# Scores on two 64-row halves of the array, and probs times v for two key tiles at a time

**Profiler page.** The page is one execution under the profiler, slowest core; times in us unless marked ns, Lnnn a source line. Parts: engine busy times, 40 slices in busy tenths (PEclk is TensorE's granted clock), DMA queues, the critical chain, the costliest instruction groups (busy, mean ns, idle before and its releaser), DMA issues.

```text
span 1120.1 us, 21007 instructions
## 1 busy us (share of the span) xinstructions
PE 1045.8 (93%) x7136; PEld 667.8 (60%) x7136; DVE 748.7 (67%) x1474; ACT 536.1 (48%) x661; POOL 86.5 (8%) x144
## 2 busy tenths in 40 slices
PE   5999489499999999999999999999999999989998
PEld 4788377355545545555554554554555554879997
DVE  5544157378858878876887887887788886843433
ACT  2344132256646656654665665665566667221111
POOL 6300002200000100010010010000001010100000
PEclk8999779699969999996999999999899999989999
DMA  4665526201000110110110111011010102000001
GB/s 169 203 205 177 169 84 238 77 24 32 29 29 28 55 36 27 38 46 18 40 42 29 37 50 32 27 47 42 26 39 30 31 14 80 13 1 20 19 0 39
DMA packets 45625, 65.41 MB, mean 58 GB/s; under 512 B 9572, under 2 KB 27620, under 8 KB 45560
## 3 DMA queue, kind: packets, MB, share of 16 engines
q1 hardware_dynamic: 45560, 64.70, 18.2%
HBM read 49.20 MB, written 13.11 MB: 56 GB/s over the span
## 4 chain that ended last, share of the span: by engine, by line
PE 86%; DVE 5%; DMA 3%; issue 3%; SPq 1%; ACT 1%; DVEq 0%; ACTq 0%
PE psum L894 23%; PE psum L919 21%; PE psum L91 20%; PE psum L907 17%; DMA tok<-in_ctx_dram 2%; PE psum L319 2%; DVE piece_max L1022 2%; DVE tok L520 1%; DMA qs<-max_lo 1%; SPq L807 1%; PE psum L887 1%; SPq L798 0%; DVE stats L512 0%; DVE tokTlo L470 0%; PE psum L370 0%
## 5 line engine op out<-in xcount | busy, mean ns | idle before, releaser
L1022 DVE TENSOR_REDUCE piece_max<-psum 128x1 f32<-128x402 f32 x1024 | 554.6, 571 | 173.6 <-PE psum L894 160.8
L987 ACT ACTIVATE probs<-psum 128x1024 f32<-128x1024 f32 (+1 forms) x416 | 425.6, 1023 | 309.1 <-PE psum L907 309.1
L894 PE MATMUL psum<-ks,qs 96*128 96x402 f32 x1024 | 379.5, 400 | 13.5 <-DVE piece_max L1022 13.1
L894 PEld LDWEIGHTS psum<-ks,qs 96*128 96x128 f32 x1024 | 184.1, 194 | 199.6 <-DVE piece_max L1022 122.0
L907 PE MATMUL psum<-qs,ks 98*128 98x512 f32 (+1 forms) x832 | 270.8, 407 | 15.4 <-DMA qs<-max_lo 15.4
L919 PE MATMUL psum<-probs,vg 128*32 128x256 f32 (+1 forms) x3328 | 273.1, 401 | 0.8 <-ACT probs L987 0.5
L907 PEld LDWEIGHTS psum<-qs,ks 98*128 98x128 f32 (+1 forms) x832 | 156.7, 193 | 24.4 <-issue 22.9
L919 PEld LDWEIGHTS psum<-probs,vg 128*32 128x32 f32 (+1 forms) x3328 | 66.5, 109 | 135.6 <-issue 124.8
L470 DVE TENSOR_TENSOR tokTlo<-psum,tokThi 128x512 fp32r<-128x512 f32 (+1 forms) x60 | 38.2, 668 | 47.8 <-ACT tokThi L395 47.4
L740 POOL COPY vg<-v 128x192 f32 (+1 forms) x64 | 15.3, 269 | 652.7 <-PE psum L919 652.7
L1453 DVE SCALAR_TENSOR_TENSOR gated<-tanh,psum 128x256 f32<-128x256 f32 x28 | 11.8, 421 | 72.1 <-ACT tanh L1427 72.1
(11 more groups left out here) (151 smaller groups left out, 743.8 us busy)
## 6 DMA issues: line engine op xcount, KB each, us to landing
ks<-k_parts SPq DMA_DIRECT2D x64, 200.1 KB
tok<-in_ctx_dram SPq DMA_DIRECT2D x12, 1024.0 KB, 5.5
qs<-q_parts SPq DMA_DIRECT2D x128, 64.0 KB
k_parts<-outhi SPq DMA_DIRECT2D x12, 256.0 KB, 2.2
k_parts<-outlo SPq DMA_DIRECT2D x12, 256.0 KB, 2.7
tok<-in_x_dram SPq DMA_DIRECT2D x2, 1024.0 KB, 5.4
q_parts<-outhi SPq DMA_DIRECT2D x8, 256.0 KB, 2.6
q_parts<-outlo SPq DMA_DIRECT2D x8, 256.0 KB, 2.8
```

The lines of the kernel that those rows point to most:

```text
L894: pe.matmul(bank[:, 0:PIECE], qs[i % FOUR][0:MROW, P * j:P * (j + 1)], ks[i % FOUR][0:MROW, STARTS[piece]:STARTS[piece] + PIECE], start=Tr ...
L987: nc.scalar.activation(probs[s % FOUR][0:keys(t), :], score_bank[s % 2][0:keys(t), :], ACT.Exp, scale=HD ** -0.5).then_inc(probs_ready, 1)
L1022: nc.vector.tensor_reduce(piece_max[i % 2][:, step:step + 1], bank[:, 0:PIECE], AX.X, ALU.max).then_inc(rows_free, 1)
```

**Timings so far.**

| engine, line | busy us | count |
|---|---|---|
| TensorE matmuls, all | 1045.8 | 7136 |
| TensorE row pieces (L894) | 379.5 | 1024 |
| TensorE scores (L907) | 270.8 | 832 |
| TensorE probs times v (L919) | 273.1 | 3328 |
| VectorE, all | 748.7 | 1474 |
| VectorE maxima of row pieces (L1022) | 554.6 | 1024 |
| ScalarE exponentials (L987) | 425.6 | 416 |

**Computes.**

```python
q = (query @ Wq).reshape(b, sq, 32, 16).transpose(0, 2, 1, 3)
k = (key @ Wk).reshape(b, sk, 8, 16).transpose(0, 2, 1, 3)
v = (value @ Wv).reshape(b, sk, 8, 16).transpose(0, 2, 1, 3)
k, v = jnp.repeat(k, 4, axis=1), jnp.repeat(v, 4, axis=1)
scores = jnp.einsum('bhqd,bhkd->bhqk', q, k) * 16 ** -0.5
probs = jax.nn.softmax(scores, axis=-1)
out = jnp.einsum('bhqk,bhkd->bhqd', probs, v)
```

**Modification.** Each operand now holds three 16-row parts (k: high, high, low; q: high, low, high) and two maximum rows, 50 rows in all, once from partition 0 and once from partition 64. The first half of the query columns lies in the lower copy of q and the second half in the upper, so each score matmul and each row piece uses one half of the array's rows, and consecutive ones use different halves. The loads of a group go from six to ten, the stores of its maxima from two to four. In a slot all row pieces now follow the scores directly, and in every second slot probs times v of the two tiles before follow them.

```diff
-ZROW, MROW = 64, 96
-SROWS = MROW + 2
+KROWS = 3 * HD
+SROWS = KROWS + 2
+HALF = QC // 2
+ROWS = 64
...
+    def piece_of(step):
+
+        j, piece = divmod(step // 2, PIECES)
+        return j, piece, step % 2
...
     def load(sp, h, i):
...
+        for half in range(2):
+            at = ROWS * half
+            for row, part, n in ((0, 0, 2), (2 * HD, 1, 1)):
+                sp.dma_start(ks[i][at + row:at + row + n * HD, :].bitcast(F32),
+                             k.k_dram[part, bass.ds(HD * g, HD), :].partition_broadcast(n)
+                             ).then_inc(loaded[i], 16)
+            for row, part in ((0, 0), (HD, 1), (2 * HD, 0)):
+                src = k.q_dram[part, bass.ds(REP * HD * g + HALF // S * HD * half, HALF // S * HD), :]
+                sp.dma_start(qs[i][at + row:at + row + HD, :].bitcast(F32).rearrange("d (h q) -> d h q", q=S),
+                             src.rearrange("(h d) q -> d h q", d=HD)).then_inc(loaded[i], 16)
...
-        j, piece = divmod(step, PIECES)
-        pe.matmul(bank[:, 0:PIECE], qs[i % FOUR][0:MROW, P * j:P * (j + 1)],
-                  ks[i % FOUR][0:MROW, STARTS[piece]:STARTS[piece] + PIECE],
+        j, piece, half = piece_of(step)
+        rows = slice(ROWS * half, ROWS * half + KROWS)
+        pe.matmul(bank[:, 0:PIECE], qs[i % FOUR][rows, P * j:P * (j + 1)],
+                  ks[i % FOUR][rows, STARTS[piece]:STARTS[piece] + PIECE],
                   start=True, stop=True).then_inc(rows_ready, 1)
...
             s = TILES * i + t
+            if s >= 2:
+                pe.wait_ge(probs_ready, TILES * FOUR * h + s - 1)
             for half in range(2):
                 mm = pe.matmul(score_bank[s % 2][0:keys(t), 512 * half:512 * (half + 1)],
-                               ks[i % FOUR][0:SROWS, P * t:P * t + keys(t)],
-                               qs[i % FOUR][0:SROWS, 512 * half:512 * (half + 1)], start=True, stop=True)
+                               ks[i % FOUR][ROWS * half:ROWS * half + SROWS, P * t:P * t + keys(t)],
+                               qs[i % FOUR][ROWS * half:ROWS * half + SROWS, :], start=True, stop=True)
...
             scores(h, i, t)
             steps = row_steps(FOUR * h + i, i, t, last)
-            for g, ii, step in steps[:1]:
+            for g, ii, step in steps:
                 rows_step(g, ii, step, last and ii == FOUR - 1)
-            p_v(h, *divmod(TILES * i + t - 1, TILES))
-            for g, ii, step in steps[1:]:
-                rows_step(g, ii, step, last and ii == FOUR - 1)
+            s = TILES * i + t
+            if s % 2 == 0:
+                p_v(h, *divmod(s - 2, TILES))
+                p_v(h, *divmod(s - 1, TILES))
```

More of the change, by code:

```diff
@@ L63 @@
 AT_WT = AT_XN + 32 * KB
+AT_PROBS = AT_WORK + 44672
 AT_GATE = 181 * KB
@@ L577, in operands @@
         ks[i] = sb(f"ks{i}", [P, SK], F32R)
-        qs[i] = sb(f"qs{i}", [P, QC], F32R)
+        qs[i] = sb(f"qs{i}", [P, HALF], F32R)
     operands(0)
@@ L586, in attend @@
     assert base[0] - k_base(nc) <= AT_EARLY_END
-    assert base[0] - k_base(nc) >= AT_RES
     operands(2)
-    assert base[0] - k_base(nc) >= AT_XN
+    assert base[0] - k_base(nc) <= AT_XN
+    base[0] = k_base(nc) + AT_XN
     operands(3)
+    base[0] = k_base(nc) + AT_PROBS
     vg = [sb(f"vg{i}", [P, TILES, 2 * HD], F32) for i in range(2)]
@@ L633, in attend @@
     TURNS = GROUPS // FOUR
+    LOADS = 16 * 10
     MOVES = 16 * (REP + 1)
-    FIXED = 3 * FOUR + 4
+    FIXED = 2 * FOUR + 4
     AHEAD = TILES + 6
@@ L720, in fix_rows @@
     def fix_rows(pool, i):
[L721 to L724, removed]
+        for low in (32, 96):
+            nc.gpsimd.memset(ks[i][low:low + 32, :].bitcast(F32), 1.0).then_inc(fixed_rows, 1)
+        pool.wait_ge(fixed_rows, 2 * (i + 1))
     def gpsimd(pool):
@@ L791, in load @@
         g = FOUR * h + i
[L792 to L799, removed]
+        if isinstance(h, int) and h == 0:
+            sp.wait_ge(fixed_rows, 2 * (i + 1))
+        for half in range(2):
[8 more added lines that the diff above has]
+                             src.rearrange("(h d) q -> d h q", d=HD)).then_inc(loaded[i], 16)
     def sync(sp):
@@ L805, in put_max @@
             for n, src in enumerate((max_hi, max_lo)):
-                row = MROW + n
-                sp.dma_start(qs[i % FOUR][row:row + 1, :].bitcast(F32).rearrange("o (j q) -> o j q", j=NQ),
-                             src[i % 2][:].bitcast(F32)).then_inc(max_loaded[i % FOUR], 16)
+                for half in range(2):
+                    row = ROWS * half + KROWS + n
+                    sp.dma_start(qs[i % FOUR][row:row + 1, :].bitcast(F32).rearrange("o (j q) -> o j q", q=P),
+                                 src[i % 2][NQ // 2 * half:NQ // 2 * (half + 1), :].bitcast(F32)
+                                 ).then_inc(max_loaded[i % FOUR], 16)
         def put_pv(h, i):
@@ L888, in rows_step_pe @@
             return
-        if isinstance(g, int) and g < 2 and step == 0:
-            pe.wait_ge(fixed_rows, 3 * (g + 1))
         if step == 0:
-            pe.wait_ge(loaded[i % FOUR], 24 * (g - i % FOUR) + 96)
-        j, piece = divmod(step, PIECES)
-        pe.matmul(bank[:, 0:PIECE], qs[i % FOUR][0:MROW, P * j:P * (j + 1)],
-                  ks[i % FOUR][0:MROW, STARTS[piece]:STARTS[piece] + PIECE],
+            pe.wait_ge(loaded[i % FOUR], LOADS * (g // FOUR + 1) if isinstance(g, int)
+                       else LOADS // FOUR * (g - i % FOUR) + LOADS)
+        j, piece, half = piece_of(step)
+        rows = slice(ROWS * half, ROWS * half + KROWS)
+        pe.matmul(bank[:, 0:PIECE], qs[i % FOUR][rows, P * j:P * (j + 1)],
+                  ks[i % FOUR][rows, STARTS[piece]:STARTS[piece] + PIECE],
                   start=True, stop=True).then_inc(rows_ready, 1)
@@ L903, in scores @@
             if t == 0:
-                pe.wait_ge(max_loaded[i % FOUR], 32 * (h + i // FOUR + 1))
+                pe.wait_ge(max_loaded[i % FOUR], 64 * (h + i // FOUR + 1))
             s = TILES * i + t
+            if s >= 2:
+                pe.wait_ge(probs_ready, TILES * FOUR * h + s - 1)
             for half in range(2):
                 mm = pe.matmul(score_bank[s % 2][0:keys(t), 512 * half:512 * (half + 1)],
-                               ks[i % FOUR][0:SROWS, P * t:P * t + keys(t)],
-                               qs[i % FOUR][0:SROWS, 512 * half:512 * (half + 1)], start=True, stop=True)
+                               ks[i % FOUR][ROWS * half:ROWS * half + SROWS, P * t:P * t + keys(t)],
+                               qs[i % FOUR][ROWS * half:ROWS * half + SROWS, :], start=True, stop=True)
             mm.then_inc(scores_ready, 1)
@@ L971, in tensor @@
             slot(TURNS - 1, i, t, True)
-        p_v(TURNS - 1, FOUR - 1, TILES - 1)
+        for t in range(TILES - 2, TILES):
+            p_v(TURNS - 1, FOUR - 1, t)
     def scalar(act):
@@ L1021, in rows_step_dve @@
             return
-        nc.vector.tensor_reduce(piece_max[i % 2][:, step:step + 1], bank[:, 0:PIECE], AX.X, ALU.max
+        j, piece, half = piece_of(step)
+        at = (NQ // 2 * half + j) * PIECES + piece
+        nc.vector.tensor_reduce(piece_max[i % 2][:, at:at + 1], bank[:, 0:PIECE], AX.X, ALU.max
                                 ).then_inc(rows_free, 1)
@@ L1077, in vector @@
             if i == 2:
-                dve.wait_ge(max_loaded[FOUR - 1], 32 * TURNS)
+                dve.wait_ge(max_loaded[FOUR - 1], 64 * TURNS)
             nc.vector.tensor_copy(parts[0][:], w[:]).then_inc(w_hi, 1)
```

**After the run.** The changed kernel took 1191.94 us (median of 4 runs, 1172.70 to 1228.13) beside 1142.49 us for the kernel before. It is slower, and the time lies inside the range of the prediction, near its upper end. TensorE's mean granted clock over the whole kernel was 0.804 to 0.867 in the four runs.

A forecast was written before the change was run, and what follows sets the result against it. TensorE was taken to bound the key-tile loop, about 700 us of the span. Pair times (-10 to +20 us), a lower clock (0 to 40 us) and free loads were summed to +8 us: 1153 us, range 1085 to 1215.

The forecast's parts named there:

- Halves overlap, scores fall to about 0.25 us and two row pieces to the time of one: Key-tile loop: overlapping half-array matmuls cut scores from 0.47 us, and TensorE's own work per pair to roughly 2.5 us.
- The row pieces ahead of two tiles of probs times v make TensorE wait, and a pair takes 3.35 to 3.5 us: Key-tile loop: with three PSUM banks feeding VectorE, the fifth row piece waits for the second's bank; 3.40 us before.
- The waits lower the busy share, and some of the clock of an earlier stretch (0.77 at 41 of 60 us busy) comes to the loop, for 0 to 40 us: Key-tile loop: waits lower TensorE's busy share and so its granted clock, adding 0 to 40 us.
- The stalls pull the clock down through much of the loop: about 1210 us: Key-tile loop, strongest way to a slower end: stalls lower the clock as in the earlier stretch; no separate chance given.
- The ten loads per group cost nothing: Operand loads: ten per group in place of six run ahead of use, adding no time.
- If the pieces spread themselves, near 1080 us: Key-tile loop, faster case: row pieces come evenly and VectorE is kept fed; no separate chance given.
- The sum is +8 us: Whole kernel: net of the pair and clock terms, giving 1153 us.
- -10 to +20: Key-tile loop: change in us over 208 pairs, from 3.35 to 3.5 us a pair against 3.40 before.

**Why the prediction was near but too low.**

The prediction said 1153 us, from 1085 to 1215, with slower by over 1% the likeliest of the three at 0.44. The kernel took 1191.94 us.

**The main cause.** The changed kernel loses its time to TensorE's granted clock: 0.78 in the mean over the key tiles of its profile, against 0.97 before. That is some 334 us at 1.2 GHz in place of 41. A pair of slots takes 4.77 us at that level and 3.22 at the full one, so the half clock cost about 334 x (1 - 3.22 / 4.77) = 109 us. Before, at 6.01 us a pair against 3.40, it cost about 41 x (1 - 3.40 / 6.01) = 18 us. The difference is some 90 us. At full clock the change gains: 3.40 - 3.22 = 0.18 us a pair, 37 us over 208 pairs. The stalls between groups take 14 us back. That gives 90 - 37 + 14 = 67 us. Measured, from the start of the first exponential to that of the last, the two profiles differ by 799.2 - 727.0 = 72 us; ahead of that stretch the changed kernel is 7 us longer, and behind it under 1 us shorter, which makes the 79 us between the profiled spans, 1198.7 and 1120.1 us. The medians are 49 us apart, so in these the clock's part is smaller than in the profiled pair.

**What makes the clock low.** In most of its stretches at half clock two things come together: waits of TensorE, at which the clock falls, and matmuls that address 48 and 50 rows in place of 96 and 98, with which it falls more often and can stay down longer. Between 240 us and the end of the key tiles the changed kernel has 19 stretches at half clock, of 3 to 37 us, where the kernel before has three of 10 to 17 us. The waits alone do not do it: the new order by itself has the same stalls between groups, and it had four such stretches of 3 to 7 us, a mean clock of 0.98 and no difference in time (1137.34 us, 1.0022 of the kernel before). The fewer rows alone do not do it either: the changed kernel without those stalls, with its loop written out and a late wait of VectorE moved, took 1069.64 us and was at full clock for all of 620 us. With the fewer rows on one half, neither side by side nor in the new order, the kernel took 1624.44 us, and TensorE, at 1.2 GHz when the key tiles began, stayed there with work all the time; the same data with zero rows up to 98 took 1125.53 us. In the changed kernel itself, 14 zero rows more in each half left 11 stretches of 7 to 17 us and took some 50 us off (1127.55 us, 0.9895 of the kernel before, where the changed kernel stands at 1.0335). The halves in the old order were slower than the change (1236.79 us): there a stretch lasted 17 to 229 us.

**What the stalls do.** With the halves, the stall of about 0.9 us between two groups is often followed by many microseconds at half clock. Issuing the two tiles in two slots took some 68 us off the changed kernel (1106.92 us, 0.9739 of the kernel before), nearly five times what the 16 stalls last. Filling the stalls with matmuls that nothing uses took some 25 us off (1153.03 us), but five drops were left that began at a filled place, with no wait of TensorE over 0.26 us in the 9 us before. So a wait is not always needed, and what starts these five stays open.

**Step by step.**
- *Halves overlap, scores fall to about 0.25 us and two row pieces to the time of one.* The overlap is there. The row pieces follow the scores after 0.34 us, where it was 0.47, less of a gain than forecast; two row pieces take 0.35 us, where it was 0.63.
- *The row pieces ahead of two tiles of probs times v make TensorE wait, and a pair takes 3.35 to 3.5 us.* The chain was right and its size a little too long: 3.22 us. VectorE started 0.38 us after the first piece, not 0.49, and two tiles of probs times v took 1.0 us, the lower end of what was assumed.
- *The waits lower the busy share, and some of the clock of an earlier stretch (0.77 at 41 of 60 us busy) comes to the loop, for 0 to 40 us.* This is the term that was mis-sized, and its reason was wrong: it is about 90 us, and it does not follow the busy share. TensorE was busy 703 of 760 us, 93%, at a mean clock of 0.78; with the waits taken away (the run of 1069.64 us) it was busy 569 of 620 us, 92%, at 1.00. The prediction read the clock from how long TensorE was busy and did not ask how much of the array the new matmuls use.
- *The stalls pull the clock down through much of the loop: about 1210 us.* This rival came nearest to what happened. What it lacked is the rows: the same stalls left the clock at 0.98 with 98 rows.
- *The ten loads per group cost nothing.* No run contradicts it: with the same ten loads, zero rows added, the old order and the stalls taken away the kernel took 960.51 us.
- *If the pieces spread themselves, near 1080 us.* Spread evenly by the old order, with the zero rows and without the stalls, the halves are worth more than that (960.51 us); spread evenly alone they lose the clock (1236.79 us).
- *The sum is +8 us.* The two terms, -10 to +20 and 0 to 40 us, have their middle at +25, or 1170 us; no row gives the 8. That the time fell inside the range is partly luck: in the profiled pair the slots came out 27 to 57 us better than their term, the clock some 50 us worse than the upper end of its own, and the 14 us of the stalls between groups were in no term.

The Trainium skill, "TensorE: Matmul & The Clock Gate", Part 1, says that the default state is throttled and that activity releases the throttle. In this case activity alone did not release it: 760 us of unbroken work on 48 and 50 rows stayed at 1.2 GHz, and the same work with zero rows up to 96 and 98 had a mean clock of 0.95. The measurement decides.

The Trainium skill, "TensorEngine Tiling (Array Packing)", Key Properties, says that tiles of the array can load weights and multiply in parallel. The trace agrees: 0.34 us in place of 0.47 from the scores to the next matmul.

**What to carry to other kernels.**

A change that makes matmuls address fewer rows must be judged with the granted clock beside it: count the stretch at either level before and after, since "busy" looks the same in both. If the clock falls, try zero rows, which cost no column (here some 50 us back on the change as it stands), and look for a stall in front of each drop, which can cost far more than its length (here some 68 us for 14 us of stalls); but fill or remove it and measure, since some drops here came without one. Then ask again which order feeds the next engine evenly: with both done, and a start at full clock, the halves in the old order took 960.51 us in place of 1142.49. What each of these edits is worth there was not measured.

**What the runs showed of the hardware that was not expected.**

- TensorE stayed at 1.2 GHz for all 760 us of a stretch in which it was busy without a gap, on 48 and 50 rows; with zero rows added up to 96 and 98 the mean granted clock there was 0.95.
- Within one half, too, the addressed rows matter: with 62 and 64 in place of 48 and 50 the mean clock over the whole kernel was 0.915 to 0.930 in place of 0.804 to 0.867 (over the key tiles of the profiles 0.93 in place of 0.78).
- The two profiled runs of the order alone and of the changed kernel have the same stalls and clocks of 0.98 and 0.78: a stall is cheap or dear by what runs around it.
- Matmuls on 48 and 50 rows held the full clock for 620 us where TensorE had no wait over 0.65 us. With the stalls between groups filled, five drops came all the same behind waits of at most 0.26 us.
- Writing out the loop took 4.5% off the kernel before (1086.56 us; 0.9455 to 0.9639). Part of that is clock: its mean over the whole kernel was 0.961 to 0.978, and 0.914 to 0.939 for the kernel before beside it.

Left open: what starts a drop where TensorE does not wait, how the share of time at the full clock depends on the number of rows between 50 and 98 (only three pairs of sizes were run), and whether what the rows hold changes it further.
